# A late token tile, three stage borders and the last product: loads, copies and stores put in another order

## What was changed

- At the start, weight blocks (0,2) and (0,3) are asked for one token tile later; product (1,0) runs ahead of the last tile's transposes; ScalarE copies tile 6 out before it normalizes tile 7.
- `bload(s+1, 0)` (B11 of the next stage) is asked for at the pass's sixth unit, not before the third unit's partial sums.
- In the wide units ScalarE makes the next unit's first copy before its own store; in the masked stage the output stores move from ScalarE's queue to SyncE's.
- The mask `me` comes in two parts: 1.5 KB per partition ahead of the last three blocks, the rest behind the first unit's `gb` and `xt`.
- The wide unit of the masked stage (`widec`) masks the next unit's weights first, adds its sums into `ot`, `m6` and `m8` and does its four `fin` (multiply by `gb`, add `xt`) last.
- The last product of the last unit is done in two halves of 256 columns, with the rest of its sum put into `ot` before, and stored half by half.

```diff
@@ sync
-                    sy.wait_ge(prod, PC[first - 1, 6])
-                    ...
-                    bload(s + 1, 0)
-                    if s >= 2:
-                        for v in range(2, 16):
+                    for v in range(2, 16):
+                        if s >= 2:
                             for h in range(2):
                                 pload(first + v, h)
+                        if v == 6:
+                            sy.wait_ge(prod, PC[first + 4, 0])
+                            ...
+                            bload(s + 1, 0)
+                sy.wait_ge(prod, PC[UC - 1, 0])
+                sy.dma_start(me[:, 256:1024], d_me[:, 256:1024]).then_inc(me_ld[0], 16)
                 for i in range(1, 4):
                     sy.wait_ge(prod, PC[UC - 1, i])
                     bload(4, i)
-                sy.dma_start(me[:, :], d_me).then_inc(me_ld, 16)
                 for v in range(16):
                     for h in range(2):
                         ...
+                            sy.dma_start(qh(d_out[v - 1], h), qh(ot, h)).then_inc(o_st[h], 16)
                         sy.dma_start(qh(gb, h), qh(d_g[v], h)).then_inc(g_ld[h], 16)
                         sy.dma_start(qh(xt, h), qh(d_xT[v], h)).then_inc(xt_ld[h], 16)
+                    if v == 0:
+                        sy.dma_start(me[:, 1024:], d_me[:, 1024:]).then_inc(me_ld[1], 16)
@@ gpsimd
-                    for n, b in {4: ((0, 2),), 5: ((1, 2), (0, 3)),
-                                 6: ((0, 0), (0, 1), (1, 3), (1, 0), (1, 1))}.get(tt, ()):
+                    for n, b in {5: ((0, 2), (1, 2)),
+                                 6: ((0, 3), (1, 3), (0, 0), (0, 1), (1, 0), (1, 1))}.get(tt, ()):
@@ tensor
+                    if (n, i) == (NU - 1, 6):
+                        for hh in range(2):
+                            if hh:
+                                te.wait_ge(c12, n)
+                            for k in range(nk):
+                                ins = te.matmul(bank(n, 3 + hh)[:, 0:256], A[:, k * 128:(k + 1) * 128],
+                                                B[:, k * 512 + hh * 256:k * 512 + hh * 256 + 256], ...)
+                            ins.then_inc(tl_p, 1)
+                        return
                 product(0, 0)
+                product(1, 0)
                 transposes(7)
@@ scalar
-                for tt in range(1, 8):
+                for tt in range(1, 7):
                     norm(tt)
                     copies(tt - 1, range(4))
+                copies(6, range(4))
+                norm(7)
-                    if n >= 2:
+                    if n >= 2 and not (wide(n - 1) and n < UC):
                         mcopy(n, 0)
...
+                    elif n < UC:
+                        mcopy(n + 1, 0)
-                    if kd == "c":
-                        ...
-                            sc.dma_start(qh(d_out[w], h), qh(ot, h)).then_inc(o_st[h], 16)
@@ vector
+                def widec(n):
+                    nx = LOADS[n + 1]
+                    maskw(n + 1, nx[0])
+                    maskw(n + 1, nx[1])
+                    ssum(n + 1, 0)
+                    maskw(n + 1, nx[2])
+                    ssum(n + 1, 1)
+                    direct(n)
+                    combo(4, 0)
+                    ssum(n + 1, 2)
+                    ve.wait_ge(cp, CC[n, 1])
+                    wide12(n)
+                    combo(4, 1)
+                    wide22(n)
+                    maskw(n + 1, nx[3])
+                    ssum(n + 1, 3)
+                    combo(4, 2)
+                    ve.wait_ge(v11, V11C[n])
+                    fin(n, q(ot, Q11), Q11, 0)
+                    ...
```

More of the change, by code:

```diff
@@ L101 @@
 A11 = [kind(n) == "g" or (npass(n) == 0 and not wide(n)) for n in range(NU)]
-V11 = [UD <= n < UC and not A11[n] for n in range(NU)]
+V11 = [UD <= n <= UC and not A11[n] for n in range(NU)]
 A11C = [sum(A11[:n + 1]) for n in range(NU)]
@@ L163, in build_nc @@
                                             sem("mcp"), sem("e32_ld"))
-        xc_st, me_st, me0_ld, me_ld, wm = (sem("xc_st"), sem("me_st"), sem("me0_ld"),
-                                                sem("me_ld"), sem("wm"))
+        xc_st, me_st, me0_ld, wm = sem("xc_st"), sem("me_st"), sem("me0_ld"), sem("wm")
+        me_ld = sems("me_ld", 2)
         b_ld = sems("b_ld", 5)
@@ L170, in build_nc @@
         p1, p2, p3, gsl, fmul, fadd = sem("p1"), sem("p2"), sem("p3"), sem("gsl"), sem("fmul"), sem("fadd")
+        tl_p, tl_m, tl_a = sem("tl_p"), sem("tl_m"), sem("tl_a")
         base = (nc.sbuf_base + 63) // 64 * 64
@@ L318, in _ @@
                             pload(first + 1, h)
-                    sy.wait_ge(prod, PC[first - 1, 6])
[L321 to L325, removed]
-                    bload(s + 1, 0)
-                    if s >= 2:
-                        for v in range(2, 16):
+                    for v in range(2, 16):
+                        if s >= 2:
                             for h in range(2):
                                 pload(first + v, h)
+                        if v == 6:
+                            sy.wait_ge(prod, PC[first + 4, 0])
+                            if s == 1:
+                                sy.wait_ge(hc_st, 16 * (KOF[1] + KCH[1]))
+                            if s == 3:
+                                sy.wait_ge(xc_st, 64)
+                                sy.dma_start(me0[:, :], d_me[:, 0:256]).then_inc(me0_ld, 16)
+                            bload(s + 1, 0)
+                sy.wait_ge(prod, PC[UC - 1, 0])
+                sy.dma_start(me[:, 256:1024], d_me[:, 256:1024]).then_inc(me_ld[0], 16)
                 for i in range(1, 4):
@@ L334, in _ @@
                     bload(4, i)
-                sy.dma_start(me[:, :], d_me).then_inc(me_ld, 16)
                 for v in range(16):
-                    n = UC + v
                     for h in range(2):
@@ L343, in _ @@
                         else:
-                            w = 4 * v - 4 + (4 if wide(n - 1) else 2 * h + 2)
+                            w = 4 * v - 4 + (4 if wide(UC + v - 1) else 2 * h + 2)
                             sy.wait_ge(fmul, w)
                             sy.wait_ge(fadd, w)
+                            sy.dma_start(qh(d_out[v - 1], h), qh(ot, h)).then_inc(o_st[h], 16)
                         sy.dma_start(qh(gb, h), qh(d_g[v], h)).then_inc(g_ld[h], 16)
                         sy.dma_start(qh(xt, h), qh(d_xT[v], h)).then_inc(xt_ld[h], 16)
-                for h in range(2):
-                    sy.wait_ge(o_st[h], 16 * 48)
+                    if v == 0:
+                        sy.dma_start(me[:, 1024:], d_me[:, 1024:]).then_inc(me_ld[1], 16)
+                sy.wait_ge(fadd, 62)
+                sy.dma_start(qh(d_out[15], 0), qh(ot, 0)).then_inc(o_st[0], 16)
+                sy.wait_ge(fadd, 63)
+                sy.dma_start(q(d_out[15], Q12), q(ot, Q12)).then_inc(o_st[1], 16)
+                for hh in range(2):
+                    cols = slice(1536 + 256 * hh, 1792 + 256 * hh)
+                    sy.wait_ge(tl_a, hh + 1)
+                    sy.dma_start(d_out[15][:, cols], ot[:, cols]).then_inc(o_st[1], 16)
+                sy.wait_ge(o_st[0], 16 * 48)
+                sy.wait_ge(o_st[1], 16 * 50)
             @blk.gpsimd
@@ L413, in released @@
                     kd = kind(n)
-                    if kd == "c" and (s == 0 or s == 1 and wide(n)):
-                        te.wait_ge(fmul, 4 * (n - UC) + s + 1)
+                    if kd == "c" and s == 0 and not wide(n):
+                        te.wait_ge(fmul, 4 * (n - UC) + 1)
                     elif s == 0:
@@ L429, in released @@
                     else:
-                        te.wait_ge(c21, n + 1 if n < UC else n)
+                        te.wait_ge(c21, n + 1)
                 def product(n, i):
@@ L473, in product @@
                             te.wait_ge(cp, CC[n, j])
+                    if (n, i) == (NU - 1, 6):
+                        for hh in range(2):
+                            if hh:
+                                te.wait_ge(c12, n)
+                            for k in range(nk):
+                                ins = te.matmul(bank(n, 3 + hh)[:, 0:256],
+                                                A[:, k * 128:(k + 1) * 128],
+                                                B[:, k * 512 + hh * 256:k * 512 + hh * 256 + 256],
+                                                start=(k == 0), stop=(k == nk - 1), skip_group_check=True)
+                            ins.then_inc(tl_p, 1)
+                        return
                     for k in range(nk):
@@ L506, in _ @@
                 product(0, 0)
+                product(1, 0)
                 transposes(7)
                 te.wait_ge(cst_ld[4], 16)
-                for n, i in PORD[1:]:
+                for n, i in PORD[2:]:
                     product(n, i)
@@ L640, in _ @@
```

(87 more changed lines are left out.)

## What the kernel has to compute

```python
xn = layernorm(x)                                   # x: 8192 x 4096
s  = xn @ (weight * block_mask).T                   # 4096 x 4096, 32x32 blocks kept if their mask sum is > 0
h  = silu(xn @ w_gate.T * s_gate) * (xn @ w_up.T * s_up)      # 11008 x 4096, int32 weights
g  = silu(h @ w_down.T * s_down)                    # 4096 x 11008
out = x + s * g
```

## Where the time went without the edit

| | before |
|---|---|
| median time | 3659.85 us (undisturbed runs 3658.38 and 3659.85) |
| profiled execution | 3659.59 us, span 3658.0 us (core 3) |
| spans of the 8 cores | 3644.4 to 3658.0 us |
| TensorE busy | 3569.5 us, 98% |
| VectorE busy | 1796.2 us, 49% |
| ScalarE busy | 499.6 us, 14% |
| granted TensorE clock, mean of core 3 | 0.988 |

### One profiled run, no edit

How to read it: one execution, slowest core, us unless ns; L and a number is a source line. 1 busy time by engine, 2 the same in 40 slices (tenths; PEclk the granted TensorE clock), 3 DMA queues, 4 the chain that set the end, 5 groups by cost and what they waited for, 6 DMA issues and landing times.

```text
span 3658.0 us, 47192 instructions; the slowest of 8 cores (3644.4 to 3658.0 us)
## 1 busy us (share of the span) xinstructions
PE 3569.5 (98%) x16651; PEld 1631.4 (45%) x16651; DVE 1796.2 (49%) x2127; ACT 499.6 (14%) x754; POOL 355.3 (10%) x629
## 2 busy tenths in 40 slices
PE   5999999999999999999999999999999999979999
PEld 3444444444444444444444444444444444434444
DVE  6554445444454445444443443333444444447776
ACT  6111111111111111111111101110000022200000
POOL 4000000000000000000000000010000001000000
PEclk7999999999999999999999999999999999999999
DMA  8767777777767767769556677669988987788885
GB/s 232 136 141 150 145 140 141 141 135 142 138 143 150 144 138 142 139 137 210 93 99 104 142 167 148 136 137 222 183 182 181 215 182 157 166 210 190 200 193 149
DMA packets 171110, 575.88 MB, mean 157 GB/s; under 512 B 17792, under 2 KB 39936, under 8 KB 165888
## 3 DMA queue, kind: packets, MB, share of 16 engines
q0 software_dynamic: 86400, 304.13, 51.3%
q1 hardware_dynamic: 43344, 187.46, 17.6%
q10 hardware_dynamic: 41136, 81.28, 6.1%
HBM read 785.13 MB, written 91.75 MB: 240 GB/s over the span
## 4 chain that ended last, share of the span: by engine, by line
PE 93%; DMA 5%; DVE 1%; issue 1%; ACT 1%; SPq 0%; POOL 0%; ACTq 0%; DVEq 0%; POOLq 0%
PE bk L475 92%; DMA pt<-ptd 1%; DMA H<-hcd 1%; DMA xs<-x 1%; DMA xt<-xT 1%; DMA gTd<-gb 1%; DMA ptd<-ot 1%; ACT xn L522 0%; ACT X L531 0%; DVE bst L653 0%; DVE Sh L714 0%; DVE X L751 0%; PE bk L406 0%; PE bk L488 0%; ACT m L558 0%
## 5 line engine op out<-in xcount | busy, mean ns | idle before, releaser
L475 PE MATMUL bk<-X,Sh 128*128 128x512 f16 x5504 | 1221.7, 379 | 1.7 <-ACT m L558 1.7
L475 PE MATMUL bk<-X,raw 128*128 128x512 f16 x4976 | 1115.4, 381 | 24.2 <-ACT m L558 13.6
L475 PEld LDWEIGHTS bk<-X,Sh 128*128 128x128 f16 x5504 | 538.3, 98 | 642.3 <-issue 2.7
L475 PEld LDWEIGHTS bk<-X,raw 128*128 128x128 bf16 x4976 | 488.6, 98 | 617.6 <-issue 36.5
L714 DVE TENSOR_TENSOR Sh<-raw,raw 128x2048 f16<-128x2048 bf16 (+2 forms) x262 | 310.2, 1184 | 591.8 <-PE bk L475 571.1
L558 ACT ACTIVATE m<-bk 128x512 f32<-128x512 f32 x445 | 264.5, 597 | 2277.1 <-PE bk L475 1887.5
L475 PE MATMUL bk<-H,Sh 128*128 128x512 bf16 x2580 | 571.5, 379 | 0.0
L475 PE MATMUL bk<-H,raw 128*128 128x512 bf16 x2279 | 513.7, 383 | 14.2 <-ACT m L558 10.8
L475 PEld LDWEIGHTS bk<-H,Sh 128*128 128x128 f16 x2580 | 252.5, 98 | 304.6 <-issue 0.4
L475 PEld LDWEIGHTS bk<-H,raw 128*128 128x128 bf16 x2279 | 224.3, 99 | 289.0 <-issue 25.1
L809 DVE TENSOR_TENSOR m<-m,m 128x512 f32<-128x512 f32 x145 | 100.4, 693 | 443.8 <-ACT m L558 443.8
(11 more groups left out here) (72 smaller groups left out, 1123.8 us busy)
## 6 DMA issues: line engine op xcount, KB each, us to landing
raw<-hwg POOLq DMA_DIRECT2D x172, 512.0 KB, 10.2
raw<-hwu POOLq DMA_DIRECT2D x172, 512.0 KB, 9.5
mk<-mask SPq DMA_DIRECT2D x128, 512.0 KB, 8.7
raw<-hwd POOLq DMA_DIRECT2D x128, 448.0 KB, 9.8
ptd<-ot ACTq DMA_DIRECT2D x64, 512.0 KB, 8.4
pt<-ptd SPq DMA_DIRECT2D x64, 512.0 KB, 9.4
raw<-hwt POOLq DMA_DIRECT2D x64, 512.0 KB, 11.4
raw<-hwd POOLq DMA_DIRECT2D x64, 480.0 KB, 12.5
```

The source lines that it names most:

```text
L475: ins = te.matmul(bank(n, s)[:, :], A[:, k * 128:(k + 1) * 128], B[:, k * 512:(k + 1) * 512], start=(k == 0 and i in first), stop=(k == nk ...
```

## Timing with the edit

The kernel now needs 0.83% less time.

The changed kernel takes 3629.2 us (3625.97 to 3630.89), against 3658.38 and 3659.85 us before: a ratio of 0.9917, with a 95% interval of 0.9893 to 0.9941. The profiled execution took 3627.63 us, its slowest core, core 2, 3626.0 us; the cores lie between 3611.9 and 3626.0 us. TensorE is busy for 3555.5 us, 98% again; before it was 3569.5 us. Times of kernels from here on are taken from the executions in which the cores of both dies were granted nearly the same clock.

The account below looks back on a forecast made before the run. TensorE was taken to bound the kernel, with only its idle time to shorten. Savings of 19 + 9 + 4 + 1.5 = 33.5 us from 3659.9 gave about 3626 us, range 3613 to 3643.

Parts of the forecast that it names:

- the change can only shorten idle time: TensorE, whole kernel: the change takes nothing from its work; idle time after the first 100 us is 39.3 us in all.
- the wait of 13.64 us: Masked stage's start: TensorE waits 13.64 us for a copy behind the wide unit's output store; most of it should go.
- The masked stage: Masked stage's start: 19 us saved, from the 7.4 us for masked weights and most of the 13.6 us copy wait.
- The chain: Masked stage's start: copy waits behind output store, store behind four sums, sums behind gb and xt, these behind whole mask; 13.64 us.
- the wait for the operand's last blocks: Masked stage's start: TensorE's 3.2 us wait for the operand stays, since its bytes are as many.
- masking first: Masked stage's start: VectorE masks the next weights first, so TensorE's 7.4 us wait for masked weights should go.
- The two down borders: Other borders: earlier copy and the 2 MB block taken out of the crowded stretch save about 9 of 15 us.
- The start: Kernel start: product (1,0) fills tile 7's 3.60 us wait, earlier copies remove 0.81 us; later weights may cost some: 4 us.
- The end: Kernel end: the split last product saves perhaps 1.5 us behind TensorE's end.
- The feared slowdown: Masked units: stores ahead of gb and xt make 15 units wait 4 us each, 60 us, ending near 3686; slower 0.02.

## Review

### Why the total came out right and its parts did not

**The sum.** Forecast were 33.5 us saved and 3626 us; measured 30.4 us (mean of the cores) and 3629.2 us. The main cause is that TensorE waits less at three stage borders and at the start: its idle time fell by 22.9 us. Two things make 25 of the 30 us. B11 of the next stage no longer competes with the stores and loads of a down pass's start: with that request alone put back, the two borders took 12.4 us more and the kernel 3640.1 us. And in the masked stage's start (13.8 us) the queues were rearranged: the mask in two parts, alone in the old kernel, shortened that stretch by 7.3 us, and the output stores off ScalarE's queue, alone, by 5.4 us.

**What the sum left out.** The forecast held that the change can only shorten idle time, and put what TensorE needs for its products at nothing. That step failed: the same products took 7.5 us less (3563.9 to 3556.4 us busy, mean of the cores). In the kernel before, the wait of 13.64 us was followed by 5.4 us at a granted clock of 0.50, the lower of its two levels, and by a product that took 6.24 us where such a product otherwise takes 3.62. With shorter waits more of the borders ran at the full clock (0.897 to 0.950 at the masked stage's start, 0.956 to 0.997 at the second down pass's). So 33.5 us of waits were forecast and 22.9 went; that the total came within 3.1 us is in part luck, because the faster products stood in for waits that stayed.

**The masked stage: 19 us forecast, 13.8 measured, of which 12.2 are waits.** This is the term that was mis-sized. The chain was right: the copy stood behind a store, the store behind four sums, the sums behind gb and xt, and these behind the whole mask. Wrong was what comes next. The forecast moved gb and xt of the first masked unit ahead of the mask's rest and did not follow those 1.5 MB further: the second unit's gb took 13.2 us, VectorE stood still for 6.67 us, and TensorE waited 6.80 us one unit later. With the mask's rest put behind the second unit's loads gb took 8.4 us, the wait fell to 2.04 us and the stretch by another 4.7 us, almost all that was missing. How the mask delays gb is shown only in part. On the slowest core the mask's rest had landed 8.3 us before gb was asked for, so gb did not stand behind it in the queue; but weights asked for beside it landed after 14.4 us instead of 10.0, and were still coming in when gb was asked for.

The forecast also said that the wait for the operand's last blocks stays, since its bytes are as many. It grew, from 3.2 to 5.3 us on the slowest cores and from 1.6 to 2.6 us on the mean of the cores. In the old kernel with the mask in two parts alone it was 2.6 us, with the stores moved alone 1.5 us; so it comes with the mask, whose first part is asked for ahead of those blocks (3 KB per partition, 768 columns of int32, and not the 1.5 KB of the list of the change).

**VectorE's new order there.** The forecast put 7.4 us on masking first. That wait did go, but with the old order put back into the changed kernel the stretch grew by 1.5 us only: a wait of 3.7 us for masked weights returned, and a later one shrank by 4.7 us. The waits here follow one another, and removing one lets the next show.

**The two down borders: about 9 us forecast, 11.3 measured (7.0 of it waits), for half the reason.** The forecast named two parts, the earlier copy on ScalarE and B11 taken out of the crowded stretch. With the earlier copy kept and B11 asked for early again, the borders took 157.9 us against 156.8 before: the copy's first wait fell, and a later one took its place, 8.57 us, because the wide unit's output stayed in its buffer for 23.8 us instead of 14.1. So, with the copy early, B11's place made all of it, and that the forecast's sum came close was luck in the shares; whether B11's place does it with the copy behind the store was not tried. Why that run was 1.1 us longer than the old kernel was not settled.

**The start: 4 us forecast, 4.6 measured.** Product (1,0) fills the time in which the last tile is awaited: the transposes' waits went from 3.60 and 0.81 us to 0.21. This product and ScalarE's earlier copies were not tried apart. Asking for the first weights later has no share that shows: with them asked for early again unit 1 ended at 118.7 us, with the change at 118.4. On the slowest cores of the two profiles 6.8 us were saved, part of it by a granted clock of 1.00 instead of 0.83 between 60 and 100 us.

**The end: 1.5 us forecast, 0.7 measured.** The last product in two halves costs TensorE 3.66 us instead of 3.62; behind it the half-width sums take 0.42 us each instead of 0.69. The first half was done at 3619.5 us, but VectorE, still at the sums of the block before, took it up at 3621.96, after TensorE's last matmul (3621.2): the halves did not overlap.

**The feared slowdown** by stores ahead of gb and xt in one queue did not come: the other 13 masked units take 310.8 us in both kernels.

**Queues and DMA engines.** The Trainium skill, page "DMA: Bandwidth & Descriptors", section "Issuing engines are not separate DMA queues", says that transfers issued from different engines share the same 16 DMA engines. This case's trace agrees: a load on SyncE's queue stretched a store on ScalarE's from 14.1 to 23.8 us. The same page, section "Queues, rings and completion order", says that each DMA engine takes a queue's descriptors in their order. The traces agree for the first masked unit: its gb, asked for in the kernel before while the whole mask was still on its way in the same queue, took 14.0 us to land; in the changed kernel, ahead of the mask's rest, 5.8. The second unit's 13.2 us are no such case on the slowest core, where the mask's rest had landed by then.

### What to carry to other kernels

At a stage border, follow every byte that is moved in a queue to whatever else is loaded beside and after it, not only to the one reader that is relieved: 1.5 MB moved out of one unit's way made the next unit's gb late by 4.8 us. Ask for a large block that is needed only a stage later when the border's own loads and stores are through, since a buffer that is stored late holds up the engine that must write it. And where several waits follow one another, judge a part by putting it back or in alone: a wait that vanished was worth 1.5 us, not its 7.4. A sum of waits alone leaves out how fast the work behind them runs; here that was 7.5 of 30.4 us.

### What the hardware showed that was not expected

A wait cost more than its length. With B11 asked for early, TensorE waited 8.57 us, the granted clock was 0.50 from 2563.5 to 2573.8 us, and the fifteen matmuls behind the wait took 6.05 us; in the changed kernel, after a wait of 0.68 us and at a clock of 1.00, they took 3.40.

The same load can cost very different times by where it falls: B11's 1.8 to 2 MB, asked for at the two borders, cost 12.4 us, some 100 us later in the same passes nothing (294.6 and 275.0 us for the rest of the passes with either).

The granted clock in the start differs between cores that do the same: from 20 to 60 us it was 0.57 to 1.00 in the kernel before and 0.74 to 1.00 after, a mean over its two levels of 1.2 and 2.4 GHz, while TensorE did groups of transposes of some 3.9 us with 2.9 us of idle time between. On a core of the old kernel at 0.83 (60 to 100 us) three products took 12.52 us, on another at 0.92 10.52 us. The starts of two single profiles are thus comparable to about 2 us only, and the mean of the eight cores is the better number.
